# First four rows of C by TensorE and ScalarE, weight part 7 split by GpSimd, other banks for up steps 6 to 8

## The diff under test

The first four rows of C are spread over the partitions by TensorE into the two sum banks (by the pick matrix and the bfloat16 rows that also give B) and copied to their buffers by ScalarE between the first decays; only rows 4 to 15 come by DMA. Load 5 is issued before the scan, load 6 right after the first two rows of B. Warming matmuls at the scan go from 10 to 4. GpSimd does four of the eight low pieces of part 4 between states 5, 6, 9 and 10. ScalarE scales part 7 in two halves inside the third norm, GpSimd makes its high and low part after h2, and VectorE no longer touches it. Up steps 6, 7 and 8 use banks of their own (in order), so nine up steps stand ahead of the flip of comb instead of eight. VectorE copies comb instead of ScalarE, then splits the high part of 8 ahead of the loop. Left out of the diff: the names of new semaphores.

```diff
 DVE_WEIGHS = [(STATES - 1, 0), (STATES - 1, 1)]
 BY_HALF = [STATES - 2, STATES - 1]
 FIRST_HIGHS = 3
-COMB_AT = 8
+COMB_AT = 9
 DIRECT_GROUPS, DIRECT_OF_GROUP = [1, 3], [3, 7]
 DIRECT = [PAIRS * g + j for g in DIRECT_GROUPS for j in DIRECT_OF_GROUP]
 BOUNDARY_LOWS = [2, 3]
 DVE_LOWS = [*(PAIRS * g + j for g in range(1, GROUPS - 1) for j in BOUNDARY_LOWS if PAIRS * g + j not in DIRECT),
             STEPS - 4, STEPS - 2, STEPS - 1]
-HIGHS = {"act": [0, 1, 2, 4, 5, 6], "dve": [3, *range(7, 16)]}
-LOWS = {"dve": [0, 1, 2, 3, *range(5, 16)], "pool": [4]}
+HIGHS = {"act": [0, 1, 2, 4, 5, 6], "dve": [3, *range(8, 16)]}
+LOWS = {"dve": [0, 1, 2, 3, 5, 6, *range(8, 16)], "pool": [4, 7]}
 BY_PRODUCTS, PRODUCT_QUARTERS = [1], 3
 SCALED_PARTS = [4]
+POOL_PART = 7
 POOL_B = [4, 8, 12]
 POOL_B_LEAD = 3
 DVE_B = [n for n in range(STATES) if n not in POOL_B]
 LOW_PIECES = 8
-LOOP_SPLITS = {3: ("high", 8), 5: ("low", 8), 7: ("high", 9), 9: ("low", 9), **{at: (what, p) for p, first, second in (
+PIECES_AT = {5: 1, 6: 1, 9: 1, 10: 1}
+C_HEAD = 4
+LOOP_SPLITS = {3: ("low", 8), 6: ("high", 9), 9: ("low", 9), **{at: (what, p) for p, first, second in (
     (10, 16, 19), (11, 23, 26), (12, 29, 32), (13, 35, 38), (14, 41, 44), (15, 47, 51))
     for at, what in ((first, "high"), (second, "low"))}}
-WARM_SOFTPLUS, WARM_SCAN, WARM_NORM, WARM_STATISTICS = 3, 10, 9, 12
+WARM_SOFTPLUS, WARM_SCAN, WARM_NORM, WARM_STATISTICS = 3, 4, 9, 12
 
 
 def build(nc, x, tok_w, cols_in, mats_in, conv_rows, dt_row, rb_in, sel_in, w1, w2, out):
...
 
         def up_banks(n):
 
-            return [half_bank[0], half_bank[1], ysum, half_bank[2]][n] if n < 4 else up_bank[n % 2]
+            return [half_bank[0], half_bank[1], ysum, half_bank[2], half_bank[0], half_bank[1], half_bank[2]][n] if n < 7 else up_bank[(n - 1) % 2]
 
         def ahead_of(n):
 
...
         def scans_until(n, h):
 
             return n + 1 + (HALVES - 1) * sum(k < n for k in BY_HALF) + (h if n in BY_HALF else 0)
+
+        def c_ready(eng, n):
+
+            if n < C_HEAD:
+                eng.wait_ge(signal["c_head"], n + 1)
+            else:
+                eng.wait_ge(c_in[n % CS], 16 * (n // CS))
 
         def keep_warm(pe, into, times):
 
...
                         into = w_split[grp % W_RING][:, :, 1, at].bitcast(F32)
                         sp.dma_start(into, w2[grp][:, at].rearrange("p (h c) -> p h c", h=2)).then_inc(direct_in, 16)
 
-            for p in range(5):
+            for p in range(6):
                 load(p)
 
             sp.wait_ge(signal["c_copied"], 1)
...
                 n = POOL_B[i]
                 sp.dma_start(bs[i % 2][:], bc_rows[n:n + 1, :].broadcast_to([P, T])).then_inc(b_in[i % 2], 16)
 
-            for n in range(STATES):
-                if n == 2:
-                    load_b(0)
-                if n == 4:
-                    load_b(1)
+            load_b(0)
+            load_b(1)
+            load(6)
+            for n in range(C_HEAD, STATES):
                 if n == 8:
                     load_b(2)
                 after(sp, signal["weighed"], n - CS + 1)
                 sp.dma_start(cs[n % CS][:], bc_rows[STATES + n:STATES + n + 1, :].broadcast_to([P, T])).then_inc(c_in[n % CS], 16)
-                if n == CS - 1:
-                    load(5)
-                    load(6)
             for p in range(7, PARTS):
                 load(p)
             sp.wait_ge(signal["o_made"], 1)
...
                 pool.tensor_tensor(dx[:, h, :], delta[:, h, :], xc[:, h, :], ALU.mult).then_inc(signal[made], 1)
 
 
-            pieces = iter([(p, i) for p in LOWS["pool"] for i in range(LOW_PIECES)])
+            pieces = iter([(p, i) for p in SCALED_PARTS for i in range(LOW_PIECES)])
             for n in range(STATES - 1):
                 pool.wait_ge(signal["scanned"], scans_until(n, 0))
-                pool.wait_ge(c_in[n % CS], 16 * (n // CS + 1))
+                c_ready(pool, n)
                 after(pool, signal["summed"], n - WEIGHED + 1)
                 if n not in BY_HALF:
                     pool.tensor_tensor(hc[n % WEIGHED][:], hs[n % SCANS][:], halves_of(cs[n % CS][:]), ALU.mult
...
                         pool.wait_ge(signal["scanned"], scans_until(n, h))
                         pool.tensor_tensor(hc[n % WEIGHED][:, h, :], hs[n % SCANS][:, h, :], cs[n % CS][:], ALU.mult
                                            ).then_inc(signal["weighed"], 1)
+                for _ in range(PIECES_AT.get(n, 0)):
+                    scaled_low(pool, *next(pieces))
                 if n + POOL_B_LEAD in POOL_B:
                     i = POOL_B.index(n + POOL_B_LEAD)
                     pool.wait_ge(b_in[i % 2], 16 * (i // 2 + 1))
...
             pool.wait_ge(signal["h1_bias_made"], 1)
             pool.tensor_tensor(h2[:], addend, h1_bias[:], ALU.add).then_inc(signal["h2_made"], 1)
 
+            for h in range(2):
+                pool.wait_ge(signal["scaled_made"], len(SCALED_PARTS) + h + 1)
+                half = slice(HALF_COLS * h, HALF_COLS * h + SPLIT_COLS)
+                pool.tensor_copy(hi_part(POOL_PART)[:, half], stage[POOL_PART % STAGES][:, half]).then_inc(signal["w_hi_pool"], 1)
+            for k in range(4):
+                first = HALF_COLS * (k // 2) + SPLIT_COLS // 2 * (k % 2)
+                at = slice(first, first + SPLIT_COLS // 2)
+                pool.wait_ge(signal["w_hi_pool"], k // 2 + 1)
+                last = pool.tensor_tensor(lo_part(POOL_PART)[:, at], stage[POOL_PART % STAGES][:, at], hi_part(POOL_PART)[:, at], ALU.subtract)
+            last.then_inc(signal["w_lo_pool"], 1)
 
             for n in range(STEPS):
                 if n in DVE_LOWS or n in DIRECT:
...
             pe.wait_ge(signal["bc_made"], 1)
             pe.wait_ge(signal["xc_made"], 2)
 
+            def spread_c(n):
+                after(pe, signal["c_head"], n - 1)
+                if n == 1:
+                    pe.wait_ge(signal["c_copied"], 1)
+                pe.matmul(ysum[1 - n % 2][:, 0:T], pick[:, STATES + n:STATES + n + 1].broadcast_to([P, P]), bc[:], start=True, stop=True
+                          ).then_inc(signal["c_spread"], 1)
+
             pe.wait_ge(signal["delta_made"], 2)
             cast(0)
+            spread_c(0)
             pe.wait_ge(signal["z_copied"], 2)
             cast(1)
             cast(2)
-            keep_warm(pe, var1_bank[:, 0:512], WARM_SCAN)
+            for n in range(1, C_HEAD):
+                spread_c(n)
+            pe.wait_ge(signal["c_head"], C_HEAD - 1)
+            keep_warm(pe, ysum[1][:, 0:512], WARM_SCAN)
 
             def skip(h):
 
                 pe.matmul(ysum[h][:, 0:T], diag_d[:, h, :], xc[:, h, :], start=True, stop=False)
 
             pe.wait_ge(signal["matrices_made"], 3)
-            pe.wait_ge(signal["c_copied"], 1)
+            pe.wait_ge(signal["c_head"], C_HEAD)
             skip(0)
             def add_up(n):
                 for h in range(HALVES):
...
                 grp, j = divmod(n, PAIRS)
                 if j == 0:
                     lo_ready(pe, 2 * grp)
-                after(pe, signal["gelu_made"], 2 * (n - (3 if n < 6 else 1)))
+                after(pe, signal["gelu_made"], 2 * (n - (3 if n < 6 else 2 if n < 9 else 1)))
                 for h in range(2):
                     k = 2 * j + h
                     into = up_banks(n)[h][:, 0:T]
...
             up(COMB_AT)
             pe.wait_ge(signal["sel_in"], 16)
             pe.wait_ge(signal["comb_made"], 1)
-            pe.wait_ge(signal["gelu_made"], 2 * 4)
+            pe.wait_ge(signal["gelu_made"], 2 * 7)
             spread(0)
             spread(1)
             pe.wait_ge(signal["small_made"], 4)
...
                     last = act.activation(decay[:, h, 1:T], delta[:, h, 1:T], ACT.Exp,
                                           scale=a_neg[:, h * STATES + n:h * STATES + n + 1])
                 last.then_inc(signal["decay_made"], 1)
+                if n < C_HEAD // 2:
+                    for i in (2 * n, 2 * n + 1):
+                        act.wait_ge(signal["c_spread"], i + 1)
+                        act.copy(cs[i][:], ysum[1 - i % 2][:, 0:T]).then_inc(signal["c_head"], 1)
             act.preload_act_table_set("silu_and_others")
             act.wait_ge(signal["z_copied"], 2)
             act.activation(zg[:], zg[:], ACT.Silu).then_inc(signal["zg_made"], 1)
...
             act.wait_ge(signal["var2_done"], 1)
             root(var2_bank[:, 0:T], 2)
 
+            def scale_half(h):
+                half = stage[POOL_PART % STAGES][:, HALF_COLS * h:HALF_COLS * h + SPLIT_COLS]
+                staged(act, POOL_PART)
+                act.activation(half, half, ACT.Copy, scale=WSCALE).then_inc(signal["scaled_made"], 1)
+
             act.wait_ge(signal["cen3_made"], 1)
             act.activation(sq[:], cen3, ACT.Square).then_inc(signal["sq3_made"], 1)
+            scale_half(0)
             act.wait_ge(signal["var3_done"], 1)
             act.wait_ge(signal["root_full_made"], 1)
```

(20 more changed lines are left out.)

## The computation

```python
# x (8,375,128): conv over 5 frames + batch norm + relu, then two residual blocks
h = tdnn(x, W, b, gamma, beta)                      # 371 frames per sequence
# block 1: selective scan, inner 256, 16 states
xz = LN(h) @ in_proj_w.T; x_in, z = split(xz)
xc = silu(depthwise_conv3(x_in)); delta, B, C = split(xc @ x_proj_w.T)
delta = softplus(delta @ dt_w.T + dt_b)
h_n[t] = exp(delta*A_n)[t] * h_n[t-1] + (delta*xc)[t]*B_n[t]   # n = 0..15
y = sum_n h_n * C_n + xc*D;  h += LN(y*silu(z)) @ out_w.T
# block 2: 64 experts, top 42 kept, all experts computed
comb = scatter(softmax(topk(softmax(LN(h) @ router_w + b), 42)))
h += sum_e comb_e * (gelu(LN(h) @ w1_e + b1_e) @ w2_e + b2_e)
```

## Where the time went without the edit

| what | value |
|---|---|
| profiled execution: time / span of its slowest core | 241.42 us / 239.6 us |
| TensorE busy (matmul) | 207.1 us, 86% |
| VectorE | 208.0 us, 87% |
| ScalarE | 170.7 us, 71% |
| GpSimd | 140.9 us, 59% |
| chain that ended last, shares | TensorE 48%, VectorE 28%, DMA 10% (of it C rows 7%), ScalarE 5% |
| a 1 MB weight part, issue to landing (median) | 6.2 us |
| a row of C, 185.5 KB broadcast (median) | 4.2 us |

### Profiler output for the unedited kernel

The page is one execution under the profiler, slowest core; times in us unless marked ns, Lnnn a source line. Parts: engine busy times, 40 slices in busy tenths (PEclk is TensorE's granted clock), DMA queues, the critical chain, the costliest instruction groups (busy, mean ns, idle before and its releaser), DMA issues.

```text
span 239.6 us, 3258 instructions; the slowest of 8 cores (232.9 to 239.6 us)
## 1 busy us (share of the span) xinstructions
PE 207.1 (86%) x1089; PEld 117.4 (49%) x1089; DVE 208.0 (87%) x269; ACT 170.7 (71%) x300; POOL 140.9 (59%) x100
## 2 busy tenths in 40 slices
PE   0699888837778889998998868999999999999994
PEld 0356435314333435455465435666666665666662
DVE  3779899994959998989999999999799999995454
ACT  4476796995573812579868586879687897988970
POOL 1520000307599979110489965849899598886970
PEclk9999999995979999999999999999999999999999
DMA  6999019258944210590026050505050000000000
GB/s 145 268 328 320 23 22 287 93 50 261 338 117 90 80 21 0 177 386 10 0 94 234 26 175 0 168 10 175 3 175 0 3 0 3 0 3 0 0 0 32
DMA packets 8481, 24.65 MB, mean 103 GB/s; under 512 B 1138, under 2 KB 5906, under 8 KB 6418
## 3 DMA queue, kind: packets, MB, share of 16 engines
q1 hardware_dynamic: 8466, 24.47, 32.8%
HBM read 24.23 MB, written 0.24 MB: 102 GB/s over the span
## 4 chain that ended last, share of the span: by engine, by line
PE 48%; DVE 28%; DMA 10%; issue 6%; ACT 5%; POOL 1%; SPq 0%; DVEq 0%; POOLq 0%
PE ysum L757 7%; DMA cs<-bc_rows 7%; PE ysum L753 6%; PE ysum L754 6%; PE pair L726 6%; PE pair L727 6%; PE pair L733 5%; DVE m L1253 4%; DVE w_split L319 4%; ACT m L934 3%; DMA x_all<-x_dram 2%; DVE hs L1136 2%; PE ysum L748 2%; DVE pair L1111 2%; PE pair L542 2%
## 5 line engine op out<-in xcount | busy, mean ns | idle before, releaser
L521 POOL TENSOR_TENSOR m_lo<-m,m_hi 128x742 f16<-128x742 f32 x47 | 95.9, 2060 | 33.6 <-ACT m_hi L940 20.2
L934 ACT ACTIVATE m<-pair,cols 128x371 f32<-128x371 f32 x126 | 64.6, 573 | 16.8 <-PE pair L733 15.1
L1253 DVE TENSOR_TENSOR m<-m,pair 128x742 f32<-128x742 f32 x60 | 53.1, 918 | 10.1 <-ACT m L934 9.0
L940 ACT CAST m_hi<-m 128x742 f16<-128x742 f32 x57 | 45.5, 812 | 5.8 <-DVE m L1253 5.8
L726 PE MATMUL pair<-x_hi,w_split 128*128 128x371 f16 x126 | 40.0, 321 | 1.7 <-ACT m L934 1.6
L727 PE MATMUL pair<-x_hi,w_split 128*128 128x371 f16 x126 | 40.0, 321 | 0.0
L754 PE MATMUL ysum<-m_hi,w_split 128*128 128x371 f16 x120 | 38.4, 320 | 0.0
L753 PE MATMUL ysum<-m_hi,w_split 128*128 128x371 f16 x120 | 38.3, 322 | 0.0
L319 DVE SCALAR_TENSOR_TENSOR w_split<-stage,w_split 128x2048 f16<-128x2048 f32 (+4 forms) x19 | 36.2, 1918 | 0.1
L672 PE MATMUL ysum<-hc,mats 128*128 128x371 f32 x64 | 27.0, 552 | 9.7 <-POOL hc L489 9.5
L757 PE MATMUL ysum<-m_lo,w_split 128*128 128x371 f16 x120 | 28.9, 323 | 3.7 <-POOL m_lo L521 2.1
(11 more groups left out here) (231 smaller groups left out, 299.0 us busy)
## 6 DMA issues: line engine op xcount, KB each, us to landing
stage<-w_dram SPq DMA_DIRECT2D x16, 1024.0 KB, 6.2
cs<-bc_rows SPq DMA_DIRECT2D x16, 185.5 KB, 4.2
x_all<-x_dram SPq DMA_DIRECT2D x8, 187.5 KB, 5.8
mats<-mats_dram SPq DMA_DIRECT2D x1, 688.0 KB, 8.8
bs<-bc_rows SPq DMA_DIRECT2D x3, 185.5 KB, 9.4
w_split<-w_dram SPq DMA_DIRECT2D x4, 128.0 KB, 5.9
tap_rows<-conv_rows_dram SPq DMA_DIRECT2D x1, 384.0 KB
tw<-tok_w_dram SPq DMA_DIRECT2D x1, 320.0 KB, 3.3
```

Of the source, the lines that this page charges most:

```text
L521: pool.tensor_tensor(m_lo[n % SPLIT_BUFS][:], m[n % BUFS][:], m_hi[n % SPLIT_BUFS][:], ALU.subtract).then_inc(signal["m_lo_made"], 1)
L934: act.activation(m[n % BUFS][:, h, :], up_banks(n)[h][:, 0:T], ACT.Gelu, scale=-1 / (XSCALE * WSCALE), bias=col["b1"][:, k:k + 1]).then_in ...
L940: act.copy(m_hi[n % SPLIT_BUFS][:], m[n % BUFS][:]).then_inc(signal["m_hi_made"], 1)
L1253: dve.tensor_tensor(m[n % BUFS][:], m[n % BUFS][:], halves_of(spread_bank[1 - grp % 2][:, 0:T]), ALU.mult).then_inc(signal["m_made"], 1)
```

## Forecast, written ahead of the run

VectorE was taken to set the scan's pace, delayed by the late first row of C, and to be on the chain at the experts' start. Sum: 241.5 - 4 + 0.5 - 1.5 = 236.5 us, between 234.0 and 239.5.

## On the chip

Run time went down by 2.8%.

The kernel after takes 234.47 us (median of 4 runs, 233.58 to 235.29) against 241.52 us before: ratio 0.9715, 95% interval 0.9671 to 0.9759. The profiled execution took 234.87 us, with a span of 233.0 us on its slowest core (239.6 before).

What follows compares the result with a forecast made beforehand.

Steps and rivals of the forecast that it cites:

- The step that summed the scan's waits: Scan: VectorE's waits from the late first row of C, 1.36 + 1.72 + 1.10 + 1.59 = 5.77 us; 4 us credited.
- the discount: Scan: 4 us credited of 5.77, as GpSimd's pieces of part 4, about 1.1 us each, run it near its limit.
- The large loads beside the later rows: Scan: later C loads would have fewer large loads beside them; no size of its own given.
- a low clock of TensorE after fewer warming matmuls: Scan: low clock covers the first adds; with part 7 late and GpSimd the pace, about 242.5 us; slower had chance 0.07.
- The step that charged 0.5 us for part 7 landing late in the norms: Third norm: ScalarE's first scaling of part 7 may wait for its 1 MB load of 6.2 us; 0.5 us charged.
- The step that put GpSimd's split of part 7 into its idle time: Around h2: the rest of part 7's split falls into GpSimd's idle time; nothing charged.
- The 0.5 us charged to up step 9: Before the experts: up step 9 between flip and spread waits for eight gelus; first product about 0.5 us later.
- The step that credited 1.5 us for the expert steps: Start of experts: 0.87 and 1.70 us of splits leave VectorE's chain or loop, 2.57 us; 1.5 us credited.
- the claim that TensorE, nearly full, could use little: Experts: TensorE, nearly full after the start, can only use gaps that it has; part of crediting 1.5 of 2.57 us.

## Afterwards

### Why the forecast of 236.5 us held, and which of its steps did not

**The main cause.** The gain is 7 us (241.5 to 234.5), and most of it is the scan: on the slowest core it went from 43.0 to 36.9 us, as VectorE no longer waits for rows of C that land late. Two parts of the change did this together, and neither alone. With the first four rows of C by TensorE and ScalarE alone, the kernel took 239.5 us; with the early load of weight part 5 and all of the rest, but the rows by DMA, 237.3; with just the rows and the early load, and nothing changed behind the scan, 235.6 (ratio 0.9744). The rows alone only move the wait: on the slowest core GpSimd then stood 4.73 us before row 4, which had been issued behind two weight parts of 1 MB and was usable 13.0 us after its issue, in place of 6.0 behind one part. The Trainium skill, page "DMA: Bandwidth & Descriptors", section "Two DMAs through the same engine are not ordered", says that within one queue of one DMA engine the descriptors start in order, though they are pipelined. The 13.0 against 6.0 us agree with that; no run here tells such an order from parts and row sharing the DMA's rate.

**The step that summed the scan's waits** took 5.77 us of waits from the slowest core's trace and credited 4, since GpSimd's four pieces of weight part 4 between the states were feared to make it the pace. The sum was right and the discount too large: the slowest core gained 6.1 us. A piece took 0.68 us between the states and not 1.1, and GpSimd did not become the pace. The pieces cost 0.4 us in the mean (scan 37.1 with them, 36.7 without); on cores without waits it is 36.9 against 36.4, and VectorE's last two products with C took 1.53 us beside a piece in place of 1.06. The mechanism was named in the right place, the late first row. The large loads beside the later rows got half a sentence and no sum of their own; without the early load the rows gave 2.0 us, and with it 5.9.

**The clock.** The forecast named a low clock of TensorE after fewer warming matmuls as a risk. It did not come: on the slowest core the granted clock was 1.00 in the scan after, where it had been 0.79 from 56 to 75 us. Before, TensorE had idled 4.96 and 2.87 us behind the late rows, and after each the granted clock was 0.50 and four adds took 2.84 us in place of 1.52; 3.3 of the 5.77 us are waits of VectorE for TensorE behind these adds. After, neither the idle time nor the slow adds are there. With TensorE kept warm through the first wait and all else as before, the kernel took 242.0 us: the low clock returned at the next late transfer, after 2.61 us of idle time. So warming through that one wait is no use, and what part of the 6.1 us is the clock's stays open.

**The step that charged 0.5 us for part 7 landing late in the norms** was not needed: the norms take 12.3 us before and after.

**The step that put GpSimd's split of part 7 into its idle time** as free failed. The stretch from x3 to the first product grew by 1.3 us (12.2 to 13.6), and the cause is GpSimd's work itself. While it ran, the routing's operation on 192 columns took 0.77 us in place of 0.36 and the making of x_lo, the low float16 part of x, 1.03 in place of 0.54. With GpSimd held back until the routing was over, they took 0.36 and 0.54 again, and the routing 10.0 us in place of 11.3, with up step 9 unchanged. The Trainium skill, page "SBUF — State Buffer", section "Who interferes with whom", says that a VectorE instruction with two SBUF inputs contends with a GpSimd instruction that reads SBUF, and one with at most one input, outside the two-port modes, does not. The trace agrees: the three MAX8 of the routing, with one input each, took 0.49 us together with and without GpSimd at work. The 0.5 us charged to up step 9, which now stands ahead of the first product, did not come either: from the routing's last operation to that product it is 2.3 us before and 2.2 after.

**The step that credited 1.5 us for the expert steps** (2.57 us of splits taken from VectorE's chain less 0.5 for the late start, and less what TensorE could not use) came near in its sum only, and partly by luck: the steps became 3.2 us shorter (124.6 to 121.4), less the 1.3 us given up in the routing, net 1.9. With part 7 put back on VectorE and the new banks kept, the expert steps took 124.6 us again and the kernel 236.9: the new banks of the up steps and the comb copy alone give nothing. A part of the 3.2 us is work that TensorE did in the longer routing (12.12 us busy there in place of 10.88). The rest is less waiting, against the claim that TensorE, nearly full, could use little: in the first 42 us of the experts it was busy for 37.60 us before and 39.13 after, and it ran full from 22 us behind the first product in place of 29.

**The sum.** Mean over the cores: +0.2 to the first scan, -3.7 scan, 0 norms, +1.3 routing, -3.2 experts, -5.4 in all. On the slowest core of each profiled execution: +1.2, -6.1, 0, +1.3 and -3.0, which is -6.6 (239.6 to 233.0). The time is that of the slowest core, and the evened-out scan gave that one more than the mean. Forecast -5.0, measured -7.05, inside the range and near its lower end. The largest miss is the discount on the scan's waits, 2.1 us on the slowest core.

### What to carry to other kernels

A small transfer on the path must be seen together with the bulk loads issued in front of it: when the first one is replaced by on-chip work, look at once at the next one in the queue; here the same wait returned four rows later, and of 5.9 us only 2.0 came. Work moved to an idle GpSimd is not free where VectorE's chain has operations with two SBUF inputs; look at the durations of the chain's own operations, not at the idle time of the engine that takes the work. On eight cores compare the stretches core by core: here the stretch that waited for DMA was uneven, and evening it out gave the slowest core 6.1 us where the mean core got 3.7.

### What was not expected of the hardware

- VectorE's high split of a whole part, 2048 columns, took 1.22 us with GpSimd idle (at 110.43) and 2.00 and 2.30 us in the loop with GpSimd at work (at 123.48 and 137.28). The copy to a half-width type of 742 columns: 0.55 against 1.21 us. GpSimd pays as well: a piece of 256 columns took 0.68 us beside VectorE's scans and, in a row of seven beside the norms in the kernel before, 0.99 each (6.94 / 7).
- The product of the experts, with one input in PSUM, took 0.92 us both with GpSimd idle (at 111.56) and at work (at 115.07).
- The scan's length differed by 5.5 us between cores that run the same program (37.5 to 43.0), while the norms and the routing agreed within 0.1 us. With less waiting for DMA the spread fell to 0.8 us.
